# Rounding the gate and up weights in the attention stage, with a third values buffer and a second turned-keys buffer

### What is the reference?

```python
x = x + tanh(g_xattn[0]) * norm(layernorm(x) + mean_over_t(scan(ctx @ W_in.T + b_in) @ W_out.T + b_out))
x = x + tanh(g_ffn[0])   * moe(layernorm(x))        # 16 experts, top 2, capacity 256, and a shared one
x = x + tanh(g_xattn[1]) * attention(layernorm(x), keys = values = [ctx, new rows], wq, wk, wv, wo)
x = x + tanh(g_ffn[1])   * mx_ffn(layernorm(x), gate_w, up_w, down_w)

def mx_dequant(t):                                   # blocks of 32 along the last dimension
    scale = max(max_abs(block) / 448, 1e-30)
    return float8_e4m3(block / scale) * scale
def mx_ffn(x, gate_w, up_w, down_w):
    h = silu(mx_dequant(x) @ mx_dequant(gate_w).T) * (mx_dequant(x) @ mx_dequant(up_w).T)
    return mx_dequant(h) @ mx_dequant(down_w).T
```

### Which lines change?

The rounding of the gate and up weights moves from the summary stage to the attention stage, four tiles in every group of four batches. There the VectorE part is spread over the steps of the projection and the ends of batches, and TensorE turns one tile per batch, between scores and output. The summary stage keeps only the weighting: it now reads four batches at a time into eight buffers instead of four, and each matmul writes 32 rows of PSUM of its own. In the attention stage V has three buffers and KT two, and both are made two batches ahead. The gate and up weights have no place in SBUF until the expert stage, and the down weights are written to HBM there and read back at the start of the last stage. The loops of the summary and attention stages are fully unrolled.

```diff
...
+    down_d = nc.dram_tensor("down_d", (P, 2, 16, D), BF16, kind="Internal").ap()
...
-        crow = [sb(f"crow{k}", [P, 3, D]) for k in range(4)]
+        crow = [sb(f"crow{k}", [P, 3, D]) for k in range(8)]
...
-        wcol = sb("wcol", [P, 3, 4, 4])
-        four = sb("four", [4, D])
-        wstage = [sb(f"wstage{k}", [P, 2, D]) for k in range(2)]
-        wr = [sb(f"wr{k}", [P, 2, D]) for k in range(2)]
-        wm = [sb(f"wm{k}", [P, 2, D]) for k in range(2)]
-        dq = [sb(f"dq{k}", [P, 2, D]) for k in range(2)]
-        scale = [sb(f"scale{k}", [P, 32]) for k in range(2)]
-        amax, inv = sb("amax", [P, 32]), sb("inv", [P, 32])
+        wcol = sb("wcol", [P, 3, 32])
+        four = [sb(f"four{k}", [P, D]) for k in range(2)]
...
+                for t in range(FOURS):
+                    if t >= 2:
+                        sp.wait_ge(row_mm, t - 1)
+                    for j in range(4):
+                        m = t % 2 * 4 + j
+                        sp.dma_start(crow[m][:, 0:2, :], ctx[4 * t + j, 0:256, :].rearrange("(c p) d -> p c d", p=P)
+                                     ).then_inc(row_a[m], 16)
+                        sp.dma_start(crow[m][0:LAST, 2, :], ctx[4 * t + j, 256:CTX, :]).then_inc(row_a[m], 16)
...
-                def part(t, k):
-                    pool.wait_ge(round_done, t + 1)
-                    if later(t, 2):
-                        pool.wait_ge(wT_ps, 2 * t - 2)
-                    r = wr[k][:, :, :].rearrange("p a n -> p (a n)")
-                    pool.tensor_tensor(r, r, wm[k][:, :, :].rearrange("p a n -> p (a n)"), ALU.subtract
-                                       ).then_inc(left_done, 1)
-                    pool.wait_ge(left_done, t + 1)
-                    pool.tensor_tensor(blocks(dq[k][:, :, :].rearrange("p a n -> p (a n)")),
-                                       blocks(wr[k][:, :, :].rearrange("p a n -> p (a n)")),
-                                       wide(scale[k][:, :], MXB), ALU.mult).then_inc(dq_done, 1)
-                repeat(pool, Steps(pool, None), 16, part, unroll=2)
...
+                for t in range(FOURS):
+                    act.wait_ge(row_mm, t + 1)
+                    if t >= 2:
+                        act.wait_ge(four_ps, t - 1)
+                    act.activation(four[t % 2][:, :], bank[t % 2][:, :], ACT.Copy).then_inc(four_out, 1)
+                    if t >= 1:
+                        keep_four(t - 1)
...
-                def part(t, k):
-                    dve.wait_ge(wst_in[k], t * 16 + (32 if k == 0 else 16))
-                    if later(t, 2):
-                        dve.wait_ge(dq_done, t - 1)
-                    flat, r, m = (v[:, :, :].rearrange("p a n -> p (a n)") for v in (wstage[k], wr[k], wm[k]))
-                    mx_scales(dve, st, flat, amax[:, :], scale[k][:, :], inv[:, :])
-                    mx_round(dve, st, flat, inv[:, :], r, m, round_done)
-                    if later(t, 1):
-                        low(t - 1)
-                    dve.wait_ge(round_done, t + 1)
-                repeat(dve, st, 16, part, unroll=2)
...
+                def weigh(t):
+                    for j in range(4):
+                        pe.wait_ge(row_a[t % 2 * 4 + j], 32 * (t // 2) + 32)
+                    if t >= 2:
+                        pe.wait_ge(four_out, t - 1)
+                    for r, (_, rows) in enumerate(CT):
+                        for j in range(4):
+                            ins = pe.matmul(bank[t % 2][32 * j:32 * j + 32, :], wcol[0:rows, r, :],
+                                            crow[t % 2 * 4 + j][0:rows, r, :], start=r == 0, stop=r == 2)
+                    ins.then_inc(row_mm, 1)
...
-                def part(t, k):
-                    if k == 0 and later(t, 2):
-                        turn_four(t)
-                    for i in range(2):
-                        pe.wait_ge(row_a[2 * k + i], t * 16 + (32 if k == 0 else 16))
-                        m = 2 * k + i
-                        for r, (_, rows) in enumerate(CT):
-                            ins = pe.matmul(bank[0][0:4, :], wcol[0:rows, r, m, :], crow[m][0:rows, r, :],
-                                            start=m == 0 and r == 0, stop=m == 3 and r == 2)
-                        ins.then_inc(row_mm, 1)
-                    pe.wait_ge(dq_done, t + 1)
-                    for n in range(2):
-                        if later(t, 1):
-                            pe.wait_ge(wT_lo, 2 * t - 1 + n)
-                        for c in range(DC):
-                            ins = pe.transpose(bank[1 + n][:, c * P:(c + 1) * P], dq[k][:, n, c * P:(c + 1) * P],
-                                               ident[:, :])
-                        ins.then_inc(wT_ps, 1)
...
+                for t in range(FOURS):
+                    weigh(t)
+                    if t >= 1:
+                        turn_four(t - 1)
...
+                def send_mx(t, k):
+                    sp.wait_ge(wT_hi, t + 1)
+                    sp.wait_ge(wT_lo, t + 1)
+                    sp.dma_start(down_d[:, :, bass.ds(t, 1), :].rearrange("p h a n -> p h (a n)"),
+                                 dnT[k][:, :, :, :].rearrange("p h c i -> p h (c i)")).then_inc(dnT_out[k], 16)
...
-        V = [sb(f"V{k}", [P, 3, 2, D], BF16) for k in range(2)]
+        V = [sb(f"V{k}", [P, 3, 2, D], BF16) for k in range(3)]
         Vn = sb("Vn", [S, 2, D], BF16)
-        KT = sb("KT", [P, 2, DC, KPAD], BF16)
+        KT = [sb(f"KT{k}", [P, 2, DC, KPAD], BF16) for k in range(2)]
...
+        def tile_of(t, n):
+            if n < 2:
+                return gate2, g["gateT"], 2 * t + n
+            return up2, g["upT"], 2 * t + n - 2
...
+                def load_tile(t, n):
+                    src, _, at = tile_of(t, n)
+                    if beyond(t, 1):
+                        sp.wait_ge(w_left, t * TILES - TILES + n + 1)
+                        apart(sp)
+                    sp.dma_start(wsrc[n][:, :], src[bass.ds(at * P, P), :]).then_inc(w_in[n], 16)
...
-                def turn_keys(b, k):
-                    if beyond(b, 1):
-                        sp.wait_ge(s_ps, b)
+                def turn_keys(b):
+                    if b >= 2:
+                        sp.wait_ge(s_ps, b - 1)
                         apart(sp)
                     for r, (t0, rows) in enumerate(KR):
                         sp.wait_ge(v_lo, b * 3 + r + 1)
                         apart(sp)
                         sp.dma_start_transpose(
-                            KT[:, :, :, t0:t0 + rows].rearrange("p h c s -> p (h c) s"),
-                            V[k][0:rows, r, :, :].rearrange("p h d -> p (h d)")).then_inc(kT_in, 16)
+                            KT[b % 2][:, :, :, t0:t0 + rows].rearrange("p h c s -> p (h c) s"),
+                            V[b % 3][0:rows, r, :, :].rearrange("p h d -> p (h d)")).then_inc(kT_in[b % 2], 16)
...
+                        if not last_of(t, GR):
+                            load_tile(t + 1, i)
                         if beyond(b, 1) and inside(b + AHEAD - 1, B):
                             send_x2(b + AHEAD - 1, k)
-                        if not (last_of(t, GR) and i == NB - 1):
-                            turn_keys(b + 1, 1 - k)
-                        if inside(b + 3, B):
-                            load_ctx(b + 3, 1 - k)
+                        if b == 0:
+                            turn_keys(1)
+                            load_ctx(3, 1)
+                        if b + 2 < B:
+                            turn_keys(b + 2)
+                        if b + 4 < B:
+                            load_ctx(b + 4, k)
...
+                def scale_tile(t, n):
+                    s = t * TILES + n
+                    pool.wait_ge(w_round, s + 1)
+                    pool.tensor_tensor(wq_[n][:, :], wq_[n][:, :], wsrc[n][:, :], ALU.subtract).then_inc(w_left, 1)
+                    pool.wait_ge(w_left, s + 1)
+                    apart(pool)
+                    pool.tensor_tensor(blocks(wq_[n][:, :]), blocks(wq_[n][:, :]), wide(wscale[n][:, :], MXB),
+                                       ALU.mult).then_inc(w_dq, 1)
...
+                def tile_hi(t, n):
+                    _, w, at = tile_of(t, n)
+                    act.wait_ge(w_ps, t * TILES + n + 1)
+                    act.activation(w[:, HI, :, bass.ds(at * P, P)],
+                                   bank[4 + n % 2][:, :].rearrange("p (c i) -> p c i", c=DC), ACT.Copy
+                                   ).then_inc(w_hi, 1)
...
-                            if beyond(b, 1):
+                        if b == 0:
+                            values_hi(1)
+                        if b + 2 < B:
+                            if b >= 1:
                                 act.wait_ge(oT_ps, b)
-                                act.wait_ge(kT_in, b * 48)
-                            values_hi(b + 1, 1 - k)
+                                act.wait_ge(kT_in[1 - k], 48 * ((b - 1) // 2) + 48)
```

(161 more changed lines are left out.)

116 lines of the change are left out of this document (52 added, 64 removed).

### What did one profiled run look like?

The page is one execution under the profiler, slowest core; times in us unless marked ns, Lnnn a source line. Parts: engine busy times, 40 slices in busy tenths (PEclk is TensorE's granted clock), DMA queues, the critical chain, the costliest instruction groups (busy, mean ns, idle before and its releaser), DMA issues. The chain is left out here.

```text
span 2272.4 us, 35937 instructions
## 1 busy us (share of the span) xinstructions
PE 1986.0 (87%) x12303; PEld 1122.4 (49%) x12303; DVE 1451.4 (64%) x2430; ACT 574.6 (25%) x1085; POOL 798.3 (35%) x632
## 2 busy tenths in 40 slices
PE   6872799899889993898898898599999999999998
PEld 1221445645467772566566666444444444444443
DVE  8967666774268884444454454367777777777774
ACT  1112122212156662332232332211111111111110
POOL 4545443343022334333343432123333333333332
PEclk9985899999989997899999999899999999999999
DMA  8737341322178874566878676313332333332322
GB/s 279 241 118 247 93 140 60 108 72 71 34 250 258 257 248 118 135 145 156 184 157 158 162 159 133 99 38 71 68 72 61 69 69 69 66 71 58 73 60 51
DMA packets 363337, 282.85 MB, mean 124 GB/s; under 512 B 249767, under 2 KB 274343, under 8 KB 363249
## 3 DMA queue, kind: packets, MB, share of 16 engines
q1 hardware_dynamic: 353104, 260.12, 43.9%
q0 software_dynamic: 10144, 21.53, 3.5%
HBM read 166.68 MB, written 62.70 MB: 101 GB/s over the span
## 5 line engine op out<-in xcount | busy, mean ns | idle before, releaser
L2131 PE MATMUL bank<-gateT,xqT 128*128 128x512 bf16 x1200 | 277.6, 381 | 24.2 <-DMA xqT<-mxb 20.3
L2131 PE MATMUL bank<-upT,xqT 128*128 128x512 bf16 x1200 | 275.3, 379 | 0.0
L2143 PE MATMUL bank<-downT,mhT 128*128 128x512 bf16 x1200 | 269.1, 381 | 6.6 <-DMA mhT<-hb 6.6
L2131 PEld LDWEIGHTS bank<-gateT,xqT 128*128 128x128 bf16 x1200 | 117.6, 98 | 168.4 <-DMA xqT<-mxb 20.8
L2012 POOL TENSOR_TENSOR hq<-hr,hscale 128x1024 f32<-128x1024 f32 x50 | 95.6, 1911 | 293.1 <-DVE hr L2093 293.1
L2143 PEld LDWEIGHTS bank<-downT,mhT 128*128 128x128 bf16 x1200 | 117.9, 98 | 150.0 <-DMA mhT<-hb 7.1
L2131 PEld LDWEIGHTS bank<-upT,xqT 128*128 128x128 bf16 x1200 | 117.4, 98 | 141.7 <-issue 0.2
L1559 POOL TENSOR_TENSOR V<-arow,V 128x512 bf16<-128x512 f32 (+1 forms) x96 | 108.2, 1156 | 157.9 <-ACT V L1617 157.9
L2083 DVE TENSOR_TENSOR hraw<-mact,bank 128x512 f32<-128x512 f32 x100 | 68.2, 682 | 129.7 <-ACT mact L2046 129.7
L2046 ACT ACTIVATE mact<-bank 128x512 f32<-128x512 f32 x100 | 59.3, 593 | 324.4 <-PE bank L2131 324.3
L1794 PE MATMUL bank<-xgT,wT 128*128 128x400 bf16 x768 | 133.3, 336 | 2.5 <-DVE xgT L1688 1.3
(11 more groups left out here) (253 smaller groups left out, 3501.0 us busy)
## 6 DMA issues: line engine op xcount, KB each, us to landing
crow<-in_ctx SPq DMA_DIRECT2D x32, 512.0 KB, 4.8
arow<-in_ctx SPq DMA_DIRECT2D x32, 512.0 KB, 4.3
gu_raw<-in_L_ffn_w_gate SPq DMA_DIRECT2D x16, 704.0 KB
gu_raw<-in_L_ffn_w_up SPq DMA_DIRECT2D x16, 704.0 KB
slots_d<-zeros SPq DMA_DIRECT2D x4, 2048.0 KB
xs<-slots_d SPq DMA_DIRECT2D x16, 512.0 KB
down_raw<-in_L_ffn_w_down SPq DMA_DIRECT2D x16, 512.0 KB, 4.5
eout_d<-eo SPq DMA_DIRECT2D x32, 256.0 KB, 2.1
```

The source lines that it names most:

```text
L2131: ins = pe.matmul(bank[2 * u + v][:, :], xqT[k][:, a, c, :], w[:, h, c, i0:i0 + D], start=n == 0, stop=n == 11)
L2143: ins = pe.matmul(bank[6 + k][:, :].rearrange("p (r q) -> p r q", r=4), hT[j][:, a, c, :], downT[:, h, 2 * j + c // 4:16:4, c % 4, :], sta ...
```

### What were the times without the change?

| | |
|---|---|
| Time, median of 3 runs | 2279.53 us (2279.42 to 2279.7) |
| The profiled execution | 2274.15 us, its span 2272.4 us |
| TensorE / VectorE / GpSimd / ScalarE busy | 1986.0 / 1451.4 / 798.3 / 574.6 us |
| Mean granted TensorE clock | 0.943 of full speed |
| Weighting matmuls (line 396) | 192, busy 92.9 us in all, the last of them started at 146.9 us |
| Last matmul of the summary stage (line 437) | started at 157.7 us |
| Score matmuls with KT (line 1838) | from 936.7 to 1443.3 us |
| KT transposes (line 1482) | 96, 1.36 us each in the median, 4.21 us at most |

### Faster or slower?

New time over old: 0.9867, so faster.

| | before | changed |
|---|---|---|
| Time, median of 4 runs | 2279.48 us (2275.6 to 2279.7) | 2247.81 us (2247.07 to 2250.13) |
| Ratio, with its 95% interval | | 0.9867 (0.985 to 0.9884) |
| Profiled execution | 2274.15 us, span 2272.4 us | 2250.13 us, span 2248.2 us |
| Mean granted clock | 0.943 | 0.935 |

A forecast was written before the change was run, and what follows sets the result against it. VectorE was taken to set the first stage's pace and TensorE the attention stage's. From 2279.5 us, 44 less (first stage), 23 less (attention), 2 more (down weights) and 4 less (clock) gave about 2210 us, range 2184 to 2240 us.

The forecast's parts named there:

- 23 us shorter: Attention stage: net of 44 us of key waits gone, less 19 us of tile transposes and 2 us for VectorE work.
- First stage, forecast 44 us less: First stage: VectorE's rounding and 128 transposes go, so the last weighting matmul comes at about 103 us, not about 147.
- two floors: First stage: 92.9 us of weighting matmuls from 11.5 us on, and about 83 us of context transfers at 284 GB/s.
- Key wait, forecast 44 us less: Attention stage: TensorE's 44.2 us in 13 waits for turned keys nearly all goes with a second key buffer.
- so nearly all of it should go: Attention stage: a second key buffer gives each transfer about 17 us more, so nearly all 44.2 us of key waits goes.
- Tile work, forecast 19 + 2 = 21 us: Attention stage: 128 tile transposes add 19.1 us of TensorE; about 135 us of VectorE work is charged 2 us.
- The charge of 2 us for waits: Attention stage: about 135 us of added VectorE work charged 2 us, in projections and batch ends.
- A mean of half idle for VectorE: Attention stage: VectorE taken as about half idle, so its added work of about 135 us was charged 2 us.
- Down weights through memory, forecast 2 us more: Hand-over of the down weights: 4.2 MB out to memory and back, mostly under other work, 2 us more.
- Clock, forecast 4 us less: Whole kernel: a busier TensorE keeps its clock a little better, 4 us less.

### Why was the prediction only half right?

The direction was right and the size was not: about 70 us were forecast and 31.7 us measured. The kernel is faster because the first stage lost 57.6 us, and by no more because the attention stage gave 23.6 us of it back and the route and expert stages 10.1 us. The main cause of the miss is the attention stage: TensorE's wait for the turned keys, 44 us, was booked as a gain of time, the other loops of the batch were not looked at, and the stage became 23.6 us longer instead of 23 us shorter. By luck the first stage gained 13.6 us more than forecast, which hides a part of that error.

- **First stage, forecast 44 us less: 57.6 us less in the traces.** Right that VectorE's rounding set the pace and that it goes. The size was short, because the 192 weighting matmuls were taken as serial, 92.9 us and so the later of two floors. (They were called nearly the same, but 11.5 + 92.9 = 104 us of matmuls and 83 us of transfers are some 20 us apart.) The last of these matmuls started at 89.1 us, where about 103 was forecast. They now write four 32-row parts of a bank and overlap: 24 of them took 2.79 us at full clock, where 24 at 0.43 us, the spacing before (12 starts within 4.7 us), would take about 10 us. That leaves the transfers as the floor: TensorE waits 45.4 us for the context rows. They ran at about 330 GB/s in this stage, not at the 284 GB/s that the first window of before showed. With the three chunks of each batch in a row, in one run, the stage ended 6.8 us later and 24 of these matmuls took 5.43 us. The Trainium skill, "TensorEngine Tiling (Array Packing)", section "Key Properties", says that tiles of the array work independently of each other; this trace agrees, with 0.12 us per matmul when the parts take turns against 0.23 us when they don't.
- **Key wait, forecast 44 us less: removed from the list of waits, not from the time.** The step "so nearly all of it should go" is where the prediction failed. The wait fell from 44.2 to 1.6 us, but 40.4 us came up ahead of the output matmuls and 13.6 us ahead of the tile transposes. With keys and values back to one buffer and one batch ahead, and all else as changed, the kernel took 0.9901 of the time of before instead of 0.9867: 51.8 us of key waits returned, 50 us of the others left, and the attention body (first scores to last output matmul) was 9.3 us longer. So the second key buffer and the second batch of lead were worth some 9 us and not 44. The forecast took the time from a row of waits, with no look at what ends next.
- **What ends next is the round trip of the residual rows, to which the attention output is added.** Their one buffer is stored, waited for and reloaded in each batch, in the same queue as the key transposes: 15.1 us from one addition to the next in the stretch read, where TensorE's batch takes 10.9 us. The addition stands in VectorE's order ahead of the split that the next output matmuls need. With a second residual buffer alone, and all work kept, the attention body fell from 533.9 to 512.8 us and the kernel to 0.979 of before. The trace before had shown the loop: VectorE waited 11.2 + 5.5 = 16.7 us ahead of the additions of these rows while TensorE still waited for keys.
- **Tile work, forecast 19 + 2 = 21 us: 30.6 to 40.5 us.** With one residual buffer the body took 533.9 us with the tile work and 503.3 us without it, with two residual buffers 512.8 us and 472.3 us. The transposes were sized rightly: 20.1 us busy for 128, against 19.1. The charge of 2 us for waits was too small. With two residual buffers TensorE waits 15.6 us for tiles that GpSimd hands on late, and 18.7 us ahead of the output matmuls, against 10.7 us without tile work. A mean of half idle for VectorE hid that a part of the fourth tile's rounding (its division by the scales and its power-of-two step) stands directly ahead of an operation that TensorE needs. Leaving out that part alone gained nothing (0.9902) while the residual rows were late too: the waits of 54.0 us became 53.1 us one batch later. What it gains with two residual buffers was not tried.
- **Both together account for the length.** Without tile work and with two residual buffers the body took 472.3 us, where the body before less its key waits is 473.5 us. The two are worth 533.9 - 472.3 = 61.6 us. That the figures meet is in part chance: TensorE still waited 23.6 us in that body, against 7.6 us besides the keys before, and its own work was 17.0 us shorter at a granted clock of 1.00 instead of 0.95. What holds it there stays open; VectorE waits 37.0 us for input rows (xin), a further reload in each batch.
- **Start of attention, not in the forecast: 7.4 us.** From the first projection to the first scores it takes 28.2 us, not 20.8; without tile work it takes 21.2 us.
- **Down weights through memory, forecast 2 us more.** Route and expert stages together are 10.1 us longer, 4.4 us of it within the expert matmuls. In the five kernels made from the changed one that leave the first stage alone the same stretch took 763 to 767 us, against 758.2 us in the one trace of before. How much of that is the store, and how much is scatter, was not tried. Reading the weights back costs nothing that shows: from the last output matmul to the end it is 817.7 against 818.0 us.
- **Clock, forecast 4 us less: not seen.** The mean granted clock went from 0.943 to 0.935. TensorE was busy 53.0 us in the first 100 us instead of 74.1 us, and the clock in those two windows was 0.79 and 0.80 instead of 0.97 and 0.90, so the expectation of a busier TensorE was wrong for the stretch where its work had been thinned out. In the attention body, where the waits only changed their place, the clock went from 0.95 to 0.96. It rose where waits really went: 0.98 with two residual buffers, and 1.00 without the tile work as well.

### What carries over to other kernels?

A wait that is removed is worth its time only down to the next loop that is nearly as long: before booking it, measure the round trip of each buffer that exists only once in the step (here 15.1 us against a step of 10.9 us) and the waits that the other engines already show. Work moved to an engine that is half idle is priced at its place in that engine's order, by what stands directly behind it, and not by the mean. When an edit makes one wait fall and the next one rise by the same amount (54.0 to 53.1 us here), neither line names the cause; look for what both wait behind.

### What did the runs show of the hardware beyond that?

- Matmuls with 128 rows (105 in one of the three chunks of a batch) and 32 columns of weights, 512 columns streamed, float32, into four 32-row parts of one bank: 24 in 2.79 us when the parts take turns, 5.43 us when each part gets its three in a row, both at full clock.
- An in-place maximum and multiplication with two constants on VectorE (line 1714, float32, 128 x 512) took 0.427 us in the median and 2.926 us at most. The long one in the timeline above ran from 1203.63 to 1206.55 us, while GpSimd split values. The timeline of GpSimd:

```profile
1203.31 0.73 POOL L396 TENSOR_TENSOR arstd<-arstd,apower 100x1 f32<-100x1 f32 x1
1204.02 3.55 POOL L1540 TENSOR_TENSOR V<-arow,V 128x512 bf16<-128x512 f32 x3
```

The Trainium skill, "SBUF — State Buffer", section "Who interferes with whom", says that VectorE operations of this kind can use a pair of ports that they share with GpSimd, and that the one that issues second is then blocked. The trace fits that they disturb each other (2.92 against 0.43 us). GpSimd was already in a small operation (line 396, 0.73 us from 1203.31 us) when VectorE's began, and VectorE's ended only after the second of the three splits shown. So it was held for longer than one of GpSimd's operations, in these times, of which GpSimd's are rough.
- Issuing a key transpose occupied SyncE's queue for 1.39 us in the median and 4.10 us at most, against 0.30 us for the residual store. Three in a row occupied it for 4.06 us and, one batch later, for 7.10 us. The store whose addition ended at 1184.97 us was issued 2.0 us later behind them.
- The reload of the residual rows was issued 7.0 us after their store in the stretch shown, and 2.6 us after it in the last three turns, when the last key transpose and the last context rows had been issued. That points at the other transfers in flight, more than at the 2.0 us of issue order, as what makes the round trip long.
